# A decoder layer's stages in another order: both rows' attentions, both cross-attentions, then the FFN, with x1 spilled to DRAM and queries turned by DMA

**Profiler page.** One profiled execution on the slowest core, in us unless ns is written; L12 is line 12 of the kernel. 1 busy time (PEld: TensorE's weight loads), 2 busy tenths in 40 slices (PEclk: granted clock), 3 DMA queues, 4 the chain that ended last, 5 costly groups with the idle time before them and its releaser, 6 DMA issues.

```text
span 1220.7 us, 17211 instructions
## 1 busy us (share of the span) xinstructions
PE 987.0 (81%) x5968; PEld 513.4 (42%) x5968; DVE 919.7 (75%) x1707; ACT 505.4 (41%) x657; POOL 179.8 (15%) x85
## 2 busy tenths in 40 slices
PE   1054999999689993189999986988729999999996
PEld 0052555454344341145555543433315554455452
DVE  5787778687988986768778798899765765766754
ACT  0315665647372200384755656322014433433422
POOL 0253000000000000000000000000055544535500
PEclk9996999999899997599999998999959999999998
DMA  9930000014114664000000330154774656557612
GB/s 321 389 165 1 1 1 1 1 56 172 49 70 144 223 233 161 1 1 1 2 1 1 138 139 36 70 191 163 301 207 105 168 159 190 137 178 202 140 70 104
DMA packets 114257, 143.19 MB, mean 117 GB/s; under 512 B 73838, under 2 KB 73841, under 8 KB 108278
## 3 DMA queue, kind: packets, MB, share of 16 engines
q1 hardware_dynamic: 97280, 106.44, 27.5%
q10 hardware_dynamic: 14102, 19.06, 4.5%
q0 software_dynamic: 2784, 16.53, 3.4%
HBM read 85.65 MB, written 39.59 MB: 103 GB/s over the span
## 4 chain that ended last, share of the span: by engine, by line
PE 40%; DVE 29%; DMA 10%; issue 9%; ACT 7%; ACTq 3%; DVEq 1%; SPq 0%; POOL 0%
PE bank L719 12%; PE bank L733 11%; DMA arena<-x_spill 7%; PE bank L766 7%; DVE arena L1017 3%; DVE arena L1084 3%; ACT arena L528 2%; DVE arena L1285 2%; DVE arena L1258 2%; PE bank L704 2%; ACTq L461 2%; DMA arena<-in_ctx_dram 2%; PE bank L862 2%; PE bank L815 2%; DVE arena L1132 1%
## 5 line engine op out<-in xcount | busy, mean ns | idle before, releaser
L766 PE MATMUL bank<-arena 128*128 128x512 bf16 x1024 | 230.3, 385 | 9.7 <-DVE arena L1132 9.7
L719 PE MATMUL bank<-arena 128*128 128x512 f16 (+3 forms) x1152 | 199.1, 328 | 7.3 <-DVE arena L1051 6.2
L733 PE MATMUL bank<-arena 128*128 128x512 f16 x864 | 197.0, 379 | 7.9 <-DVE arena L1070 7.9
L766 PEld LDWEIGHTS bank<-arena 128*128 128x128 bf16 x1024 | 99.3, 99 | 133.6 <-DVE arena L1132 15.3
L719 PEld LDWEIGHTS bank<-arena 128*128 128x128 f16 x1152 | 104.2, 98 | 99.2 <-DVE arena L1051 9.1
L1017 DVE BATCH_NORM_STATS2 arena<-arena 128x6 f32<-128x512 f32 x192 | 127.1, 688 | 8.7 <-issue 4.0
L733 PEld LDWEIGHTS bank<-arena 128*128 128x128 f16 x864 | 83.0, 98 | 104.9 <-DVE arena L1070 11.5
L426 POOL DMA_DIRECT2D arena<-wq_split x1 | 0.7, 737 | 746.8 <-PE bank L760 746.8
L528 ACT ACTIVATE arena<-arena 128x2048 f32<-128x2048 f32 x32 | 66.5, 2091 | 99.8 <-DVE arena L1017 63.2
L815 PE MATMUL bank<-arena 128*128 128x512 f16 x256 | 97.9, 383 | 0.0
L820 PE MATMUL bank<-arena 128*128 128x512 f16 x256 | 97.7, 382 | 0.0
(11 more groups left out here) (206 smaller groups left out, 1589.7 us busy)
## 6 DMA issues: line engine op xcount, KB each, us to landing
arena<-in_ctx_dram SPq DMA_DIRECT2D x32, 1024.0 KB, 5.0
arena<-x_spill SPq DMA_DIRECT2D x16, 1024.0 KB, 6.9
out_dram<-arena SPq DMA_DIRECT2D x16, 1024.0 KB, 4.8
arena<-in_x_dram SPq DMA_DIRECT2D x6, 2048.0 KB, 17.9
x_spill<-arena ACTq DMA_DIRECT2D x6, 2048.0 KB, 7.4
arena<-in_L_ffn_Wu_dram SPq DMA_DIRECT2D x4, 1024.0 KB, 9.8
arena<-in_x_dram SPq DMA_DIRECT2D x4, 1024.0 KB, 12.3
wu_split<-arena POOLq DMA_DIRECT2D x8, 512.0 KB, 8.3
```

The lines of the kernel that those rows point to most:

```text
L719: last = nc.tensor.matmul(SB[k % 2][:, 0:n], KT[:, lk, c, s * P:(s + 1) * P], QT[:, lq, c, a:a + n], start=c == 0 and i == 0, stop=c == DC ...
L733: last = nc.tensor.matmul(PO[t % 2], A[:, la, a:a + P], V[:, h % 2, s, lv, :], start=s == 0 and i == 0, stop=s == t and i == 2)
L766: last = nc.tensor.matmul(SB[t % 2], q1T[:, t, k, :], Q2[:, s % 2, k, :], start=k == 0, stop=k == KC - 1)
```

**Timings so far.**

| | before |
|---|---|
| time, median of 3 (lowest to highest) | 1227.5 us (1219.11 to 1239.72) |
| profiled execution's own time / its span | 1222.46 us / 1220.7 us |
| PE (TensorE matmul) busy | 987.0 us, 81% of the span |
| DVE (VectorE) busy | 919.7 us, 75% |
| ACT (ScalarE) busy | 505.4 us, 41% |
| POOL (GpSimd) busy | 179.8 us, 15% |
| moved by DMA | 143.19 MB, mean 117 GB/s |

**Task.**

```python
# 1: attention, sigmoid instead of softmax, causal; Q, K, V are the normalised x times vectors
#    q_bind, k_bind, v_bind, each alpha * sign(bv) (alpha: mean |bv| of the head)
scores = einsum('bthd,bshd->bhts', xh * q_bind, xh * k_bind) * HD ** -0.5
attn = where(causal, sigmoid(scores * 4.0), 0.0)
x = x + einsum('bhts,bshd->bthd', attn, xh * v_bind)
# 2: cross-attention: both operands quantised to 8 bits, one 1024x2048 @ 2048x2048 product a row
x = x + matmul(fake_quant(layernorm(x)), fake_quant(ctx))
# 3: FFN: a router picks 8 of 512 slots a token, weighted values through two projections,
#    a gate from a small gelu network and from the variance
h = layernorm(x)
x = x + h + gate(h) * (softmax(top8(h @ Wq.T ...)) @ aux_values @ Wvd.T @ Wvu.T)
```

**Change tried.**

- The loop over rows is unrolled into one sequence of G = 8 groups (row, head): eight attentions, then eight slices of cross-attention (64 products `m`), then the FFN.
- x1 (x after attention) goes to DRAM tile by tile (`x1_spill`) and is loaded again for quantisation and once more, tile by tile, as the residual `xt`; row 1's x is loaded by pieces of 128 x 512 for its norm, its values (`xa`) and its residual (`xr`).
- Queries are turned by `dma_start_transpose` (64 of them), as are the quantised x tiles (16); TensorE's `turn` and ScalarE's copies of it are gone. The values carry a factor `crow` (multiplied in on GpSimd) so that keys are the queries times a sign.
- GpSimd adds the attention's result to the residual and issues the stores. In the cross-attention, ScalarE adds the row term, GpSimd the column term, and VectorE's one operation adds the product. GpSimd does half of the column sums.
- Scores and values have three PSUM banks each, not two, the cross-attention six.
- The splitting of the FFN's weights and the slot-value products (64 fp32 matmuls) move from the prologue into groups 1 to 3; the FFN's weights are loaded and its first tiles normalised during the cross-attention. The FFN's steps themselves stay, with other buffers.

```diff
+            def turn_v(g, t):
+                sp.wait_ge(v_ready, NT * g + t + 1)
+                if g > 0:
+                    sp.wait_ge(scores_ready, NPC * (g - 1) + PC_UNTIL[t])
+                sp.dma_start_transpose(QT[:, t].rearrange("p l c n -> p (l c) n"), V[:, g % 2, t, :])\
+                    .then_inc(qt_landed[t], 16)
...
+            def attended(g, t):                      (GpSimd)
...
+                pool.tensor_tensor(xs, xs, otmp[:, n % 2, :], ALU.add).then_inc(x1_ready, 1)
...
+                pool.dma_start(x1_d[(g // H) * NT + t, :, h * HD:(h + 1) * HD], xs).then_inc(x1_stored[t], 16)
...
+            for g in range(G):                       (TensorE)
+                scores(g, 0)
+                scores(g, 1)
+                for s in range(2, NT + 2):
+                    if s < NT:
+                        scores(g, s)
+                    values(g, s - 2)
+                    if (g, s - 2) in M1_AFTER:
+                        slot_values(M1_AFTER[g, s - 2])
+
+            def col_sums(S):
+                pe.wait_ge(tree_ready, S + 1)
+                if S >= 2:
+                    pe.wait_ge(cb_ready, S - 1)
+                nc.tensor.matmul(CS[S % 2], ones16, tree[:, 0, :], start=True, stop=True).then_inc(cols_ready, 1)
...
+            col_sums(0)
+            for m in range(NM):
+                product(m)
+                if m % NT == NT - 1 and m < NM - 1:
+                    col_sums(m // NT + 1)
...
+                    last = ts(KT[:, t0:t1, :, c, :], QT[:, t0:t1, :, c, :],
+                              sgnqk[:, (g % H) * DC + c:(g % H) * DC + c + 1], None, ALU.mult)
+                last.then_inc(kt_ready, 1)
...
+            def crossed(m):
+                dve.wait_ge(mm_ready, m + 1)
+                dve.wait_ge(addcb_ready, m + 1)
+                stt(xt[m % 16], MM[m % 6], S12, xt[m % 16], ALU.mult, ALU.add).then_inc(mm_used, 1)
...
+            for m in range(NM):
+                S, t = m // NT, m % NT
+                crossed(m)
+                if m >= 1:
+                    count_x2(m - 1)
+                if m == 1:
+                    second_norm(1)
+                if t in CTX_AT and S < B * NS - 1:
+                    quant_ctx(4 * (S + 1) + CTX_AT[t])
+                if m % 4 == 1 and 5 <= m < 4 * NT + 4:
+                    quant_x(NT + m // 4 - 1)
...
+                if t == 7 and S < B * NS - 1:
+                    add_rows(S + 1)
```

More of the change, by code:

```diff
@@ new lines, in _ @@
+            for t in range(NT):
+                turn_v(0, t)
+            for g in range(G):
+                for s in range(NT):
+                    at = (g, s)
+                    if at in ROW_LOAD:
+                        load_row(ROW_LOAD[at])
+                    if g >= H - 1 and (g - H + 1) * NT + s + 4 < H * NT:
+                        load_xa((g - H + 1) * NT + s + 4)
+                    if g >= H:
+                        load_xr((g - H) * NT + s)
+                    if at in X_LOAD:
+                        p = X_LOAD[at]
+                        if p < NT:
+                            load_x1row(p)
+                        else:
+                            load_ctx(p - NT)
+                    if g < G - 1:
+                        turn_v(g + 1, s)
+                    if at in X_SCALE and X_SCALE[at] < NT:
+                        turn_x(X_SCALE[at])
+                    for i in PEAK_LOAD.get(at, ()):
+                        load_peak(i)
+                    if at == (2, 2):
+                        load_m1(0)
+                    if at in M1_LOAD:
+                        load_m1(M1_LOAD[at])
+                    for i in CUT_LOAD.get(at, ()):
+                        load_cut(i)
+                    if at == (2, 7):
+                        for m in range(4):
+                            load_xa(m)
@@ L357, in _ @@
-            for n in range(4):
-                load(n)
-            turn(0)
-            turn(1)
+                if n >= 3:
+                    sp.wait_ge(stored[n % 3], 16 * (n // 3))
+                sp.dma_start(out_r[n], Y[n % NY]).then_inc(stored[n % 3], 16)
+            for m in range(8):
+                load_xt(m)
+            load_ctx(4)
+            load_ctx(5)
+            for m in range(NM):
+                S, t = m // NT, m % NT
+                if m + 8 < NM:
+                    load_xt(m + 8)
+                if m >= 3:
+                    store_xt(m - 3)
+                if t in (2, 3) and S < B * NS - 1:
+                    load_ctx(4 * (S + 1) + t)
+                if t in (5, 6) and S < B * NS - 2:
+                    load_ctx(4 * (S + 2) + t - 5)
+                if m % 4 == 2 and m < 4 * NT:
+                    load_x1row(NT + m // 4)
+                if m % 4 == 2 and 6 <= m < 4 * NT + 4:
+                    turn_x(NT + m // 4 - 1)
+                if m == 50:
+                    for q in range(2):
+                        sp.wait_ge(q1t_landed[q], 16 * NT)
+                    sp.wait_ge(rowsum_ready, NTT)
+                    load(0)
+                if m == 57:
+                    load(1)
+                if m == 60:
+                    turn(0)
+                if m == 62:
+                    turn(1)
@@ L361, in _ @@
+            for m in range(NM - 3, NM):
+                store_xt(m)
+            load(2)
+            load(3)
             for n in range(NTT + 2):
@@ new lines, in add_half @@
+            def add_half(S, q):
+                pool.wait_ge(q2_ready, 4 * S + 2 * q + 2)
+                if q == 0 and S >= 1:
+                    pool.wait_ge(cols_ready, S)
+                pool.tensor_tensor(tree[:, 4 * q:4 * q + 4, :], Q2[S % 2][:, 8 * q:8 * q + 4, :],
+                                   Q2[S % 2][:, 8 * q + 4:8 * q + 8, :], ALU.add).then_inc(half_ready, 1)
+            pool.wait_ge(row_copied, 8)
+            for t in range(NT):
+                bind(0, t)
+            for g in range(G):
+                for s in range(NT):
+                    at = (g, s)
+                    if g < G - 1:
+                        for t in NORM_AFTER[s]:
+                            bind(g + 1, t)
+                    if s >= 3:
+                        attended(g, s - 3)
+                    if at == (3, 0):
+                        pool.wait_ge(peaks_done, 1)
+                        pool.partition_all_reduce(gm3[:, 0:3], mx3[:, 0:3], P, bass.bass_isa.ReduceOp.max)\
+                            .then_inc(peaks_all, 1)
+                    if at == (3, 5):
+                        pool.wait_ge(bu_cut, 3)
+                        pool.dma_start(bu_d.rearrange("k p n -> p k n"), bu_part).then_inc(bu_kept, 16)
+                    if at == (4, 0):
+                        pool.wait_ge(peaks_done, 2)
+                        pool.partition_all_reduce(gm3[:, 3:4], mx3[:, 3:4], P, bass.bass_isa.ReduceOp.max)\
+                            .then_inc(peaks_all, 1)
+                    if at == (7, 4):
+                        add_half(0, 0)
+                    if at == (7, 7):
+                        add_half(0, 1)
+                for t in range(5, NT):
+                    attended(g, t)
@@ new lines, in _, with scores @@
+            pe.wait_ge(row_copied, 8)
+            pe.wait_ge(consts_cast, 3)
+            def scores(g, s):
+                for k in PC_OF[s]:
+                    _, a, w, _ = PIECES[k]
+                    n = NPC * g + k
+                    if n >= 3:
+                        pe.wait_ge(sig_ready, n - 2)
+                    if k == 0:
+                        pe.wait_ge(kt_ready, 3 * g + 1)
+                    if k == 1:
+                        pe.wait_ge(kt_ready, 3 * g + 3)
+                    t0, t1 = a // P, (a + w) // P
+                    for c in range(DC):
+                        for i, (lk, lq) in enumerate(((0, 0), (0, 1), (1, 0))):
+                            last = nc.tensor.matmul(SB[n % 3][:, 0:w].rearrange("p (t n) -> p t n", n=P),
+                                                    KT[:, s, lk, c, :], QT[:, t0:t1, lq, c, :],
+                                                    start=c == 0 and i == 0, stop=c == DC - 1 and i == 2)
+                    last.then_inc(scores_ready, 1)
@@ new lines, in values @@
+            def values(g, t):
+                n = NT * g + t
+                pe.wait_ge(attn_ready, NPC * g + PC_UNTIL[t])
+                if n >= 3:
+                    pe.wait_ge(out_used, n - 2)
+                for s in range(t + 1):
+                    a = STORE[s] + (t - s) * P
+                    for i, (la, lv) in enumerate(((0, 0), (0, 1), (1, 0))):
+                        last = nc.tensor.matmul(PO[n % 3], A[:, la, a:a + P], V[:, g % 2, s, lv * HD:(lv + 1) * HD],
+                                                start=s == 0 and i == 0, stop=s == t and i == 2)
+                last.then_inc(out_ready, 1)
@@ new lines, in product @@
+            def product(m):
+                S, t = m // NT, m % NT
+                b, s = S // NS, S % NS
+                if s == 0:
```

(135 more changed lines are left out.)

1517 lines of the change are left out of this document (723 added, 794 removed).

**Effect.** Run time went up by 0.83%.

The changed kernel takes 1237.2 us (median of 20 runs, 1228.99 to 1249.85); the kernel before, timed beside it, 1229.82 us (median of 20). The ratio is 1.0083, with a 95% interval of 1.006 to 1.0105: some 1% slower, where 1045 us was forecast. The profiled execution took 1240.22 us, its span is 1238.3 us.

What follows compares the result with a forecast made beforehand. TensorE was taken to bound the attentions and nearly the cross-attentions; prologue 55 + attention 398 + cross-attention 260 + passage 15 + FFN 314 = 1042 us, predicted as 1045 us, range 1000 to 1098.

Steps and rivals of the forecast that it cites:

- Bound where the change acts: Whole kernel before: TensorE bounds the attentions and nearly bounds the cross-attentions; the time to be had stands between them.
- Prologue 55 us, FFN with its passage 329 us: Start and end: prologue without weight splitting 55 us; 15 of 29 us stay before the FFN, whose 314 us are unchanged.
- Eight heads at 47 us and 15 us of slot values, 398 us: Attention: heads at 50.7 us less 3.4 of turns make 379 us; with 15 us of slot-value products and few waits, 398.
- has room for the work moved in: Attention: VectorE, busy 156 of 203 us before, loses the residual add and most key work, so can take moved work.
- The turns taken off: Attention: each head's 50.7 us falls by 3.4 us because the turns go.
- Each slice boundary of the cross-attention holds TensorE for 4 us, 260 us in all: Cross-attention: eight slices of 27.8 us are 223; boundaries of about 4 us and some late context pieces make 260.
- Contention: Cross-attention held to 194 GB/s: 84 MB take 433 us; with 15 us lost elsewhere, kernel ends at 1230 us; very unlikely.
- The chance of 0.03: Whole kernel: chance 0.02 of ending within 2% and 0.01 of ending slower, against 0.97 for over 2% faster.

**Why the prediction was wrong.**

The forecast was 1045 us (1000 to 1098), faster with a chance of 0.97; measured were 1237.2 us, a ratio of 1.0083 to the kernel before. The main cause: the time won between the stages (58 us in the prologue, the passages between the rows) was lost again inside them, 100 us in the attention and 91 in the cross-attention. Side jobs were put in between the attention's and the cross-attention's own steps, on ScalarE, GpSimd, VectorE and in SyncE's queue, each of which takes its work in program order. Where a side job waits for a DMA round trip or another engine, the next sigmoid or context piece stands behind it, and TensorE waits in the end. Asking for one context piece earlier in SyncE's queue, with no work changed, took the kernel from 1237.2 to 1199.4 us; that edit, the half sums of the context's columns moved from GpSimd to VectorE, and a second buffer for row 0's x1 tiles together took it to 1168.1 us, with the cross-attention at 290 and the attention at 486 us. These edits account for 61 of the 91 us of the cross-attention (a part of them through a second cause, that GpSimd's and VectorE's operations held each other up); in the attention the runs show the cause for some 40 of the 100 us, and the rest stays open.

- *Bound where the change acts.* That TensorE bounds the attention and that the time to be had stands between the stages was right for the kernel before. Those gaps were in fact closed: the first scores start at 58.7 us and not 116.7, and no passage is left between the rows.
- *Prologue 55 us, FFN with its passage 329 us.* Right: 58.7 and 330.6 us.
- *Eight heads at 47 us and 15 us of slot values, 398 us.* This step failed; it took 498 us. The sum had 4 us for added waits, on top of the 9 us of idle TensorE that its pace of the old heads holds; TensorE stood idle for 79 us. That VectorE "has room for the work moved in" is a statement on the mean, and it was so (busy 344 of 498 us), but nothing follows from it on waits. Shown by leaving them out: two reductions on GpSimd, 0.4 and 0.6 us long but with 13.1 and 15.6 us of idle GpSimd around them (the kernel 22 us shorter, their two groups 14); the splitting of the weights, where ScalarE waited 19.2 us for its stores (five sixths left out: the kernel 37 us shorter, its group 19, a later stage 10). Loading x1 tiles a step earlier made their groups 5 us shorter. So some 60 of the 100 us of the attention stay without an experiment of their own; the trace shows ScalarE's wait for a weight block (5.45 us) even in a group that looks plain. TensorE's own work was sized a little low: the score and value products took 413 us for the 396 before, as the granted clock was 0.83 in the group with the longest waits and 1.00 in a plain one, and the slot values 20 us for 15. The turns taken off were 3.4 us a head in the sum and 3.9 in the row; that changes the term by 4 us at most.
- *Each slice boundary of the cross-attention holds TensorE for 4 us, 260 us in all.* This step failed too. The 4 us were right only where row 1's tiles are no longer being quantised: 3.8 and 4.4 us. At the ends of row 0's slices it was 13.3, 18.4, 18.7 and 18.7 us, and 32.7 us at the end of row 1's first; the stage took 351 us. The forecast read the column sum's last link and not the chain in front of it: the last context piece was asked for 13 us late, behind the wait for an x tile and the 5.3 us in which the issue of a transpose holds the queue. In the longest wait it stood behind the FFN's weight loads as well and landed 24 us after its issue, not 8. Asking first gave 36 us back, the half sums on VectorE, by themselves, 29 us; with both (and the second x1 buffer) three of row 0's boundaries cost 4.4 to 6.2 us, near the 4 of the forecast.
- *"Contention" as the way to end slower, at 1230 us.* The time was nearly met, by luck: this way had 433 us of cross-attention at 194 GB/s and 15 us lost elsewhere, and there were 351 us at 235 GB/s and 100 us lost in the attention. Nor was 235 GB/s a limit for the stage: with the three edits together the same bytes moved at 285 GB/s. But in the 25 us under the FFN's weight loads the DMA engines were full, at 346 GB/s (the forecast's estimate for full engines was 315), and TensorE waited for a context piece that came late by it. Elsewhere in the stage it was GpSimd and VectorE that contended: one VectorE step of 0.69 us took a mean of 3.03 us beside GpSimd's half sums, and 0.69 us again when they were moved. The page "SBUF — State Buffer" of the Trainium skill (section on SBUF's two separate sides) says that the port pair these two share is an exclusive lock held for a whole instruction, and that the loser blocks; the trace agrees, with VectorE's step ending 0.5 us after GpSimd's 4.97 us operation. The chance of 0.03 given to all outcomes that are not over 2% faster was far too low for a change that moves 97 MB more and triples GpSimd's work.

**What to carry to other kernels.**

A spare share of an engine's busy time isn't by itself a place for a side job: an engine or DMA queue that runs in order passes every wait of the job on to what stands behind it. Put the load that the next stage needs ahead of anything that waits in the same queue, above all ahead of a bulk load (one context piece landed 24 us after its issue behind the FFN's weights, and after 8 us without them), and read at each insertion who waits behind it and how long its round trip is. When work is moved to GpSimd, count what its long operations do to VectorE's fast ones on the same path.

**What the runs showed of the hardware.**

- Issuing one DMA transpose of a 128 x 2048 tile held SyncE's queue for 5.1 to 5.5 us in seven of the eight cases of the cross-attention (2.0 in the last), against 0.3 to 0.6 us for most plain DMAs, and for 1.8 to 3.1 us in the attention. The smaller ones of the attention took a median of 1.3 us and up to 8.8 us.
- Around a GpSimd reduction over partitions of 0.39 and 0.61 us, GpSimd stood idle for 5.8 and 8.0 us before and 7.3 and 7.7 us after, with nothing released in that time that the profile shows. The page "GPSIMD Engine Reference" of the Trainium skill (Instruction dispatch) gives about 6 us, without a visible instruction, for the first call to a freshly loaded GpSimd kernel; the length would fit, but that code was loaded here, and each time anew, is not shown by any run.
- A VectorE step of 0.69 us (128 x 2048 bf16, in place) took up to 4.43 us beside a GpSimd operation of 4.97 us.
- Behind bulk loads at a DMA share of 1.00 and 346 GB/s, a 1 MB load landed 24 us after its issue; another of the same size, at a share of 0.79 in its slice, 8 us.
